# Loading a context tile into the space of its transposed halves, and transposing two tiles by one DMA

### What does this kernel compute?

```python
x_in = _ln(ctx, lnkv_g, lnkv_b); k = x_in @ wk + bk; v = x_in @ wv + bv
slots = q_mu + exp(q_logsig) * layernorm(x)
for _ in range(3):
    prev = slots
    q = _ln(slots, lnq_g, lnq_b) @ wq + bq
    logits = einsum('bnd,bkd->bnk', k, q) / scale
    attn = softmax(logits, axis=-1) + EPS_ATTN
    attn = attn / attn.sum(axis=1)
    upd = einsum('bnk,bnd->bkd', attn, v)
    slots = upd @ wu + bu + prev
    slots = gelu(_ln(slots, lnm_g, lnm_b) @ w1 + b1) @ w2 + b2 + slots
    slots = _ln(slots + cond[:, None, :], lnp_g, lnp_b)
x = x + slots
x = x + ffn(layernorm(x))     # two quantized linear layers, hidden width 2048, GELU between
```

### Which lines change?

The raw tiles are loaded into the second half of the sample's buffer, where each tile covers exactly the bytes that its two transposed halves will take (the layout of `xT` now has the tile outermost). The load is split in two: tiles 0 to 2, and tiles 3 to 5, each part with a semaphore of its own. The load now waits for `Lb` of sample b - 3's last round, and `x_hi`, which writes the first half, waits for its `Ub`. Two neighbouring tiles are transposed by one DMA of all 128 rows, so that the padding of the transposed half with zeros goes and more rows of the untransposed one are padded. Both tables of steps are new: in `SLOT_LAG` the two parts of the load stand earlier in the slot; some steps have another lag; `FIRST_STEPS` is reordered too (not shown).

```diff
@@ SLOT_LAG: (kind, key, lag); the rows of the table that hold the loads and transposing transfers
-    ("smax1", 2, 2), ("smax2", 2, 2), ("sq1", 0, 0), ("qb", 1, 1), ("x_hi", 3, 0), ("x_T", 1, 0), ("sq2", 0, 0),
-    ("x_T", 2, 0), ("t3", 2, 3), ("hat_q", 0, 0), ("q_lo", 1, 1), ("x_T", 0, 0), ("r_p", 2, 3), ("exp", 2, 2),
...
-    ("x_T", 3, 0), ("f_load", 0, 3), ("plo", 2, 2), ("exp", 1, 1), ("x_T", 4, 0), ("f_x1", 0, 3), ("q_hi", 0, 0),
-    ("c_load", 0, 0), ("q_lo", 0, 0), ("f_s1", 0, 3), ("U", 2, 2), ("x_T", 5, 0), ("Ub", 2, 2), ("rc1", 1, 1),
-    ("un1", 2, 2), ("rc2", 1, 1), ("un2", 2, 2), ("f_s2", 0, 3), ("L", 0, 0), ("u_hi", 2, 2), ("Lb", 0, 0),
...
-    ("plo", 1, 1), ("exp", 0, 0), ("x_load", 0, -1), ("s1a", 2, 2), ("rc1", 0, 0), ("rc2", 0, 0), ("f_q1", 0, 3),
-    ("U", 1, 1), ("s1b", 2, 2), ("pm", 0, 0), ("phi", 0, 0), ("x_bn", 0, -1), ("f_qa", 0, 3), ("x_bn", 1, -1),
...
+    ("f_rn", 2, 4), ("sq2", 1, 1), ("x_lo", 2, 0), ("L", 2, 2), ("r_q", 1, 1), ("sq1", 0, 0), ("q_lo", 2, 2),
...
+    ("f_T2o", 1, 4), ("q", 1, 1), ("x_load", 0, -1), ("r_q", 0, 0), ("f_T2", 2, 4), ("f_T2o", 2, 4), ("hat_q", 0, 0),
...
+    ("L", 1, 1), ("x_load", 1, -1), ("tq_hi", 0, 0), ("Lb", 1, 1), ("t3", 2, 3), ("f_q2", 3, 4), ("f_T2", 3, 4),
+    ("tq_lo", 0, 0), ("r_p", 2, 3), ("smax1", 1, 1), ("c_load", 1, 1), ("x_lo", 5, 0), ("lnp", 2, 3), ("exp", 2, 2),
+    ("f_T2o", 3, 4), ("q", 0, 0), ("rc1", 2, 2), ("x_T", 2, 0), ("beta", 2, 3), ("x_T", 1, 0), ("x_bn", 0, -1),
+    ("qb", 0, 0), ("smax2", 1, 1), ("x_bn", 1, -1), ("x_T", 3, 0), ("x_bn", 2, -1), ("x_bn", 3, -1), ("exp", 1, 1),
+    ("q_hi", 0, 0), ("rc1", 1, 1), ("rc2", 1, 1), ("pm", 1, 1), ("rc2", 2, 2), ("f2", 0, 4), ("x_T", 4, 0),
+    ("x_T", 5, 0), ("q_lo", 0, 0), ("pm", 2, 2), ("L", 0, 0), ("f_out", 0, 4), ("x_ag", 0, -1), ("phi", 1, 1),
...
+    ("f_be", 0, 3), ("u_lo", 1, 1), ("f_q1", 0, 3), ("rc2", 0, 0), ("pm", 0, 0), ("un1", 2, 2), ("n_bn", 0, -1),
+    ("phi", 0, 0), ("WU", 1, 1), ("un2", 2, 2), ("n_ag", 0, -1), ("WUb", 1, 1), ("plo", 0, 0), ("f_qa", 0, 3),
+    ("f_qb", 0, 3), ("u_hi", 2, 2), ("U", 0, 0), ("x_hat", 0, -1), ("f_qc", 0, 3), ("s1a", 1, 1), ("f_qd", 0, 3),
+    ("Ub", 0, 0), ("u_lo", 2, 2), ("x_hi", 0, -1), ("WU", 2, 2), ("f_T", 0, 3), ("s1b", 1, 1), ("s1c", 1, 1),
...
@@ -361,9 +356,6 @@
     return P if j < NT - 1 else TAIL
-def turned_rows(j):
-
-    return P if j < NT - 1 else TURNED_TAIL
 def build(nc, ins, out):
@@ -383,10 +375,10 @@
     xbig = sb("xbig", [P, NBUF * XW])
-    raw = [xbig[:, b * XW:b * XW + NT * D].rearrange("p (j d) -> p j d", j=NT) for b in range(NBUF)]
+    raw = [xbig[:, b * XW + NT * D:(b + 1) * XW].rearrange("p (j d) -> p j d", j=NT) for b in range(NBUF)]
     xn = [xbig[:, b * XW:b * XW + NT * D].bitcast(F16).rearrange("p (j q d) -> p j q d", j=NT, q=2)
           for b in range(NBUF)]
-    xT = [xbig[:, b * XW + NT * D:(b + 1) * XW].bitcast(F16).rearrange("p (q c n) -> p q c n", q=2, c=C)
+    xT = [xbig[:, b * XW + NT * D:(b + 1) * XW].bitcast(F16).rearrange("p (j q c n) -> p j q c n", j=NT, q=2, c=C)
           for b in range(NBUF)]
     W = {n: sb("w_" + n, [P, 2, C, D], F16) for n in MATRICES}
     fw1 = sb("fw1", [P, C, H], F8)
@@ -465,7 +457,7 @@
     whole = {"A": psum[:, 4:8, :], "M": M_raw, "w1": natural["1"], "w2": natural["2"]}
     loads = """vec_in g511_in bias_in cond2_in b2_in early_in row_in last_in_q last_in_k last_in_v last_in_1
-        w_in_q w_in_k w_in_v w_in_u w_in_1 w_in_2 cond_out fb1_in w_in0 w_in1 xt_in0 xt_in1 xt_in2 x_in0 x_in1 x_in2 noise_in0 noise_in1 noise_in2 noise_in3
+        w_in_q w_in_k w_in_v w_in_u w_in_1 w_in_2 cond_out fb1_in w_in0 w_in1 xt_in0 xt_in1 xt_in2 xa_in0 xa_in1 xa_in2 xb_in0 xb_in1 xb_in2 noise_in0 noise_in1 noise_in2 noise_in3
         cond_in0 cond_in1 ffnx_in out_done""".split()
     inner = """ident x_pads_set zeros eps_set e_last_set vec_turned pool_chain dve_chain head_chain clip_low f_inv1 f_inv2""".split()
     sm = {n: ctx.enter_context(nc.semaphore(n)) for n in loads + inner}
@@ -493,12 +485,13 @@
     def buffer(ring, kind, key, b):
         return RING[(ring, kind, key, b)][0]
-    def x_loads(b):
-        return 32 * (b // NBUF + 1)
+    def x_loaded(eng, part, b):
+
+        eng.wait_ge(sm[f"x{'ab'[part]}_in{b % NBUF}"], 16 * (part + 1) * (b // NBUF + 1))
     def x_pads(b):
-        return xn[b][ZERO_FROM:TURNED_TAIL, NT - 1, :, :], xT[b][:, :, :, (NT - 1) * P + TURNED_TAIL:NT * P]
+        return xn[b][ZERO_FROM:P, NT - 1, :, :]
     def rows_of(s):
         return s.rearrange("p (c k) -> p c k", c=C)
@@ -551,28 +544,37 @@
                     after_head(sp, "cond2_set")
                     sp.dma_start(cond_dram, cond2).then_inc(sm["cond_out"], 16)
             elif kind == "x_load":
-                full, src = (NT - 1) * P, ins["ctx_1024"][b]
+                src = ins["ctx_1024"][b]
                 if b == 1:
                     after_head(sp, "h_T", ("v", C - 1))
                 elif b == 2:
                     after_head(sp, "h_M", C - 1)
                     after_head(sp, "h_lo", ("w1", C - 1))
                     after_head(sp, "h_lo", ("w2", C - 1))
-                after(sp, "Ub", ROUNDS - 1, b - NBUF)
+
+                after(sp, "Lb", ROUNDS - 1, b - NBUF)
                 if b == 0:
-                    sp.wait_ge(sm["x_pads_set"], 2)
+                    sp.wait_ge(sm["x_pads_set"], 1)
                 elif b < NBUF:
-                    sp.wait_ge(sm["x_pads_set"], 2 + b)
                     after(sp, "pad", 0, b)
                 i = b % NBUF
-                sp.dma_start(raw[i][:, 0:NT - 1, :], src[0:full, :].rearrange("(j p) d -> p j d", p=P)).then_inc(sm[f"x_in{i}"], 16)
-                sp.dma_start(raw[i][0:TAIL, NT - 1, :], src[full:N, :]).then_inc(sm[f"x_in{i}"], 16)
+                half, full = NT // 2 * P, (NT - 1) * P
+                if l == 0:
+                    sp.dma_start(raw[i][:, 0:NT // 2, :], src[0:half, :].rearrange("(j p) d -> p j d", p=P)
+                                 ).then_inc(sm[f"xa_in{i}"], 16)
+                else:
+                    sp.dma_start(raw[i][:, NT // 2:NT - 1, :], src[half:full, :].rearrange("(j p) d -> p j d", p=P)
+                                 ).then_inc(sm[f"xb_in{i}"], 16)
+                    sp.dma_start(raw[i][0:TAIL, NT - 1, :], src[full:N, :]).then_inc(sm[f"xb_in{i}"], 16)
             elif kind == "x_T":
-                r, i = turned_rows(l), b % NBUF
-                after(sp, "x_lo", l, b)
-                sp.dma_start_transpose(xT[i].rearrange("p q c n -> p (q c) n")[:, :, l * P:l * P + r],
-                                       xn[i][0:r, l, :, :].rearrange("p q d -> p (q d)")).then_inc(sm[f"xt_in{i}"], 16)
+                i = b % NBUF
+                if l % 2 == 1:
+                    after(sp, "x_lo", l - 1, b)
+                    after(sp, "x_lo", l, b)
+                    sp.dma_start_transpose(xT[i][:, l - 1:l + 1, :, :, :].rearrange("p j q c n -> p (j q c) n"),
+                                           xn[i][:, l - 1:l + 1, :, :].rearrange("p j q d -> p (j q d)")
+                                           ).then_inc(sm[f"xt_in{i}"], 16)
             elif kind == "n_load":
                 after(sp, "f_x1", 0, b - STATES)
                 sp.dma_start(state[own][0:K, :], ins["x"][b]).then_inc(sm[f"noise_in{own}"], 16)
@@ -737,11 +739,11 @@
                 if i == 1 and b < LANES:
                     after_head(pe, "h_Mout", C - 1)
                 if l == 0:
-                    pe.wait_ge(sm[f"xt_in{b % NBUF}"], 16 * NT * (b // NBUF + 1))
+                    pe.wait_ge(sm[f"xt_in{b % NBUF}"], 16 * (NT // 2) * (b // NBUF + 1))
                 for j in range(NT):
                     for c in range(C):
                         for a in range(2):
-                            mm = pe.matmul(scores[i][:, j // 3, (j % 3) * K:(j % 3 + 1) * K], x[:, a, c, j * P:(j + 1) * P],
+                            mm = pe.matmul(scores[i][:, j // 3, (j % 3) * K:(j % 3 + 1) * K], x[:, j, a, c, :],
                                            S[lane][:, 0, c, :], start=(j % 3 == 0 and c == 0 and a == 0), stop=False,
                                            skip_group_check=True)
                 mm.then_inc(sm["L"], 1)
@@ -750,7 +752,7 @@
                 after(pe, "q_lo", l, b)
                 for j in range(NT):
                     for c in range(C):
-                        mm = pe.matmul(scores[i][:, j // 3, (j % 3) * K:(j % 3 + 1) * K], x[:, 0, c, j * P:(j + 1) * P],
+                        mm = pe.matmul(scores[i][:, j // 3, (j % 3) * K:(j % 3 + 1) * K], x[:, j, 0, c, :],
                                        S[lane][:, 1, c, :], start=False, stop=(c == C - 1), skip_group_check=True)
                 mm.then_inc(sm["Lb"], 1)
             elif kind == "U":
@@ -841,8 +843,7 @@
             instruction.then_inc(sm["dve_chain"], 1)
             dve.wait_ge(sm["dve_chain"], links[0])
-        for x in x_pads(0):
```

(124 more changed lines are left out.)

257 lines of the change are left out of this document (67 added, 190 removed), and 36 rows, old and new, of tables (FIRST_STEPS, LAST_STEPS).

### What does the profiler show before the change?

One profiled execution on the slowest core, in us unless ns is written; L12 is line 12 of the kernel. 1 busy time (PEld: TensorE's weight loads), 2 busy tenths in 40 slices (PEclk: granted clock), 3 DMA queues, 4 the chain that ended last, 5 costly groups with the idle time before them and its releaser, 6 DMA issues.

```text
span 1213.3 us, 35121 instructions
## 1 busy us (share of the span) xinstructions
PE 1074.7 (89%) x14761; PEld 845.6 (70%) x14761; DVE 1007.9 (83%) x2011; ACT 583.2 (48%) x1362; POOL 472.9 (39%) x473
## 2 busy tenths in 40 slices
PE   5997788889899999999998989999999999997764
PEld 2456577677768786878777777868687877885542
DVE  5899876879798988989897979797988989776564
ACT  1354475545445453646453544546353635453432
POOL 1242322444444444444443444544444444423210
PEclk9997899999999999999999999999999999998897
DMA  9387662250506050322223050505041322200000
GB/s 279 112 162 232 197 160 96 63 143 9 134 8 133 10 116 27 76 67 59 81 40 99 21 123 9 135 8 128 14 95 49 63 75 41 44 19 24 16 14 7
DMA packets 130693, 96.81 MB, mean 80 GB/s; under 512 B 99581, under 2 KB 99605, under 8 KB 129386
## 3 DMA queue, kind: packets, MB, share of 16 engines
q1 hardware_dynamic: 129984, 94.49, 30.8%
q10 hardware_dynamic: 554, 0.09, 0.1%
HBM read 67.13 MB, written 3.31 MB: 58 GB/s over the span
## 4 chain that ended last, share of the span: by engine, by line
DVE 42%; PE 22%; DMA 13%; issue 9%; POOL 7%; ACT 6%; SPq 0%; DVEq 0%; ACTq 0%; POOLq 0%
DMA xbig<-in_ctx 10%; PE psum L630 4%; DVE st L863 4%; PE psum L768 3%; DVE st L968 3%; DVE xtmp L985 3%; POOL xbig L1274 3%; DVE state L872 3%; DVE hbuf L1125 2%; PE psum L622 2%; DVE hat L869 2%; DVE state L1065 2%; DVE S L1020 2%; DVE st L1129 2%; ACT e L1221 2%
## 5 line engine op out<-in xcount | busy, mean ns | idle before, releaser
L1271 POOL TENSOR_TENSOR st<-st,const 100x1 f32<-100x1 f32 x176 | 115.5, 662 | 264.8 <-DVE st L866 264.6
L1274 POOL TENSOR_TENSOR xbig<-xtmp,xbig 128x512 f16<-128x512 f32 x96 | 129.6, 1356 | 108.6 <-ACT xbig L1241 108.6
L630 PE MATMUL psum<-w_M,S 128*100 128x512 f16 x576 | 140.1, 391 | 13.6 <-ACT S L1230 13.6
L630 PE MATMUL psum<-w_w,S 128*100 128x512 f16 x576 | 137.2, 385 | 3.7 <-ACT S L1237 3.7
L622 PE MATMUL psum<-S,w_A 128*128 128x100 f16 x2304 | 114.3, 208 | 12.1 <-ACT S L1209 12.1
L1221 ACT ACTIVATE e<-psum,st,const 128x100 f32<-128x100 f32 x288 | 120.7, 432 | 1.9 <-ACT st L1215 0.4
L622 PEld LDWEIGHTS psum<-S,w_A 128*128 128x128 f16 x2304 | 108.1, 98 | 17.9 <-issue 14.9
L744 PE MATMUL psum<-S,xbig 128*128 128x100 f16 x2304 | 110.6, 207 | 9.1 <-DMA xbig<-xbig 6.9
L744 PEld LDWEIGHTS psum<-S,xbig 128*128 128x128 f16 x2304 | 105.9, 97 | 14.2 <-issue 9.8
L768 PE MATMUL psum<-phi,xbig 128*128 128x100 f16 (+1 forms) x2304 | 114.5, 210 | 0.0
L630 PEld LDWEIGHTS psum<-w_M,S 128*100 128x100 f16 x576 | 70.1, 128 | 62.5 <-issue 19.8
(11 more groups left out here) (154 smaller groups left out, 2223.4 us busy)
## 6 DMA issues: line engine op xcount, KB each, us to landing
xbig<-in_ctx SPq DMA_DIRECT2D x16, 1280.0 KB
cond<-cond_b SPq DMA_DIRECT2D x48, 200.0 KB
hbuf<-in_L_ffn_w SPq DMA_DIRECT2D x8, 1024.0 KB, 5.3
row_fb<-in_L_ffn_w SPq DMA_DIRECT2D x8, 1024.0 KB, 5.7
state<-in_x SPq DMA_DIRECT2D x16, 200.0 KB
ffx<-in_x SPq DMA_DIRECT2D x16, 200.0 KB
out_x<-ffx SPq DMA_DIRECT2D x16, 200.0 KB
xbig<-in_ctx SPq DMA_DIRECT2D x16, 164.0 KB
```

The lines of the kernel that those rows point to most:

```text
L630: mm = pe.matmul(bank[0:K, :], s[:, c, :], W[w][:, a, c, :], start=(first and c == 0 and a == 0), stop=(not first and c == C - 1))
L1271: pool.tensor_tensor(dst[0:n, :], var, col(MHALF, n), ALU.pow).then_inc(sm[kind], 1)
L1274: return pool.tensor_tensor(dst, src, hi, ALU.subtract)
```

### What were the times without the change?

| | |
|---|---|
| time, median of 3 runs | 1213.42 us (1212.49 to 1214.36) |
| profiled execution: its own time, its span | 1215.08 us, 1213.3 us |
| TensorE matmul (PE) busy | 1074.7 us, 89% |
| VectorE (DVE) busy | 1007.9 us, 83% |
| ScalarE (ACT) busy | 583.2 us, 48% |
| GpSimd (POOL) busy | 472.9 us, 39% |
| granted TensorE clock, mean | 0.973 |
| DMA, mean over the span | 80 GB/s |
| chain of waits: DVE, PE, DMA, issue, POOL, ACT | 42, 22, 13, 9, 7, 6% |

### What was predicted before the run?

The prediction took the steady part to be bound by a chain alternating between engines, close to TensorE's own need. From 1213.4 us it subtracted 23.8 and added 7, giving 1197 us, 8 in 10 between 1178 and 1219.

### What happened to the run time?

Slower: a run takes 5.6% more time than it did.

The changed kernel took 1280.3 us, median of 4 runs (1277.77 to 1282.57), against 1212.95 us for the kernel before in the same comparison: a ratio of 1.0559, 95% interval 1.0529 to 1.0588. It is 67 us slower. The profiled executions differ by 62.9 us (spans of 1276.2 and 1213.3 us): TensorE stood idle for 46.5 us more of it and was busy for 16.4 us more, with the same 14761 matmuls.

What follows compares the result with a forecast made beforehand.

Steps and rivals of the forecast that it cites:

- TensorE's wait for the transposed halves doubles, 7 us lost: Transposing transfers before the logits: a pair starts only with its second tile, so TensorE's 6.9 us wait doubles, 7 us lost.
- the load is taken off the chain: Context load between last update matmul and statistics: it starts after the last logits instead, so VectorE's 23.8 us wait goes.
- matmuls and the work of the other engines stay as they are: Whole kernel: matmuls and the work of VectorE, ScalarE and GpSimd were to stay unchanged, adding nothing to the sum.
- The other side as it was named: Two-tile transposing DMA takes far over twice one's time, landing late every sample: about 1225 us; slower overall given 0.25.

### Why was the prediction wrong?

The prediction was 1197 us, faster, and the kernel took 1280.3 us, 5.6% slower.

**The main cause.** The new table of steps puts the load of the next sample directly ahead of the current sample's three transposing transfers, on the one queue (SyncE's) that issues both. The transfers stay behind the load while it waits for its own condition. Then the first of them takes 7.55 to 8.94 us to issue, right behind the load, and the second and third wait their turn, so the last pair of tiles is issued late: 5.4 and 6.5 us after it was ready, in two samples that follow each other. TensorE's wait for transposed halves rose from 6.9 to 67.0 us. This was shown from both sides. With the loads issued by ScalarE instead, and the order untouched, the kernel took 1222.2 us (1.0052 of before). With the new tables but the transfers put ahead of the load, it took 1235.7 us (1.0158). With both tables of before and the one step moved so that the load stands ahead of the last transfer, it took 1291.4 us (1.0672), where the same code without that move took 1209.4 us (0.9941).

**Step: TensorE's wait for the transposed halves doubles, 7 us lost.** This is the step that failed. The prediction took the wait of before, 6.9 us, and doubled it because a pair starts only with its second tile; it measured 67.0 us, 60.1 more. Pairing was not mis-sized: under the tables of before it added about 8 us (1209.4 against 1196.9 us, compared by their ratios to the kernel before, 0.9941 and 0.9876), and TensorE's wait rose from 7.8 to 18.1 us. What the sum had no term for is the order within the issuing queue. The new tables were read for what they do to the load's consumer, the statistics put well behind it, and not for what stands behind the load in its own queue. Both were in the diff: `x_load` 0 and 1 come ahead of `x_T` 1, 3 and 5, and the load waits for `Lb` of the last round, three samples back. Under the new tables pairing costs more, 1280.3 against 1262.0 us with single tiles (1.0559 and 1.0388), and it is the smaller part of the loss there too.

**Step: the load is taken off the chain.** The prediction counted as gone the 23.8 us in which VectorE stood still for the load. The mechanism was right: the wait vanished, and with only this part of the change, under the tables of before and with a transfer for each tile, the kernel took 1196.9 us, a ratio of 0.9876 or 15 us. In the profiled executions the stretch from the first to the last logits took 1033.4 us there and 1058.8 before, 25.4 less, close to the 23.8; the opening and the end together were 5 us longer. That 1196.9 us is the predicted number is luck: that kernel has neither the pairs nor the new tables.

**Step: matmuls and the work of the other engines stay as they are.** TensorE was busy 1091.1 us where it had been 1074.7, with the same 14761 matmuls. The rows of three stretches around one late transfer, start:end and length in us, then PE, PEld, DVE, ACT and POOL busy, granted clock, DMA share and GB/s:

```profile
610.00:618.30 8.30, 3.66 (x16) 1.92 (x16) 7.02 (x16) 4.56 (x16) 2.34 (x2) 1.00 1.10 190
618.40:622.10 3.70, 3.70 (x51) 3.70 (x52) 0.00 (x0) 0.00 (x0) 1.27 (x1) 0.56 0.32 98
622.20:626.00 3.80, 3.80 (x89) 3.80 (x86) 2.28 (x6) 1.81 (x8) 0.76 (x1) 1.00 0.24 93
```

TensorE stood idle from 613.7 to 618.3 us; the clock granted for the matmuls after it was 0.56, near the lower of the two levels (1.2 GHz), and back at 1.00 (2.4 GHz) in the next stretch. The 48 matmuls of the logits took 3.81 us there, where they took 2.30 in the kernel before. That is 1.5 us more on top of the wait. Over the run this group of matmuls was busy 22.8 us longer, of which shorter busy times of other groups gave some back; before and after, with busy us, mean ns of one, and idle us before it:

```profile
L744 PE MATMUL psum<-S,xbig 128*128 128x100 f16 x2304 | 110.6, 207 | 9.1 <-DMA xbig<-xbig 6.9 <-issue 1.8 <-ACT S L1212 0.4
L746 PE MATMUL psum<-S,xbig 128*128 128x100 f16 x2304 | 133.4, 227 | 67.8 <-DMA xbig<-xbig 67.0 <-ACT S L1211 0.4 <-issue 0.2
```

With the load moved ahead of the last transfer in the tables of before, the same group took 132.7 us, and 114.2 without the move: the slower matmuls came with the late transfer there too.

**The whole change under the tables of before** took 1209.4 us (0.9941), about 7 us faster: the direction of the forecast, at less than half the 16 us that it gave.

**The other side as it was named.** The prediction's strongest way to a slower kernel was a transfer of two tiles that takes far more than twice the time of one and lands late every sample. Its symptom is what happened, late transposed halves at each sample, but its cause is not: under the tables of before a pair took a median of 1.93 us to issue and landed a median of 4.4 us after it was issued, a single tile of the kernel before 1.27 and 3.4 us, and with single tiles under the new tables TensorE still waited 55.4 us.

**What stays open.** With the loads on ScalarE the profiled execution is still 8.7 us longer than before (1222.0 and 1213.3 us). The first logits start 7.3 us later (88.4 and 81.1 us), the stretch from the first to the last logits is 4.1 us shorter, and the rest after it is 5.5 us longer; why the new tables' opening and end are longer was not taken apart. Nor was it fully separated how much of a long issue comes from sharing the load's queue and how much from following it closely. The trace of the kernel with the loads on ScalarE says something on it: there, eleven transfers of pairs were issued 1.9 us after the load's first part (768 KB) had gone out on ScalarE's queue, and took 3.1 to 3.7 us to issue. In the tables of before with the load moved ahead, eleven were issued 1.8 to 2.1 us behind a whole load (1444 KB) on their own queue, and took 6.8 to 8.6 us. The sizes differ, so the two causes are not fully apart.

### What carries over to other kernels?

When a load is started earlier, look at the queue that issues it, not only at the engine that consumes it: list what stands behind it there, and when each of those is wanted. A short transfer that the critical engine waits for does not belong directly behind a megabyte of load on the same queue; put it ahead, or issue the load from an engine with slack. The order within the issuing queue has a cost of its own: moving one entry of the table cost 7% here (1291.4 against 1209.4 us, 1.0672 and 0.9941 of the kernel before).
